# The last three head pairs in halves of 256 queries, and the projection's bias by TensorE

## The diff under test

Stages 29 to 31 are cut into six halves of 256 queries, in the order of HALVES (the first half of all three pairs is done before the second halves of pairs 30 and 31). A half has three score units: two of four key blocks and one of two, and its first unit needs no mask. Values and denominators of a half share one `ov` bank, so that halves alternate between two banks. Tile 12 is projected between the halves, after half 3, and its first layer norm stands among halves 4 and 5 in VectorE's program; tile 13's projection follows the last half. The bias of the projection of tiles 12 to 15 is added by one more matmul per half tile (`blk` with `bo`) instead of by GpSimd. The banks of the tail, the order of two transfers and the waits in front of the last four feed-forward products change with it. The stages up to 28 stay as they are. The diff is cut: removed loops that the new order replaces, and matching small edits, are left out.

```diff
+HALVES = ((29, 0), (29, 1), (30, 0), (31, 0), (30, 1), (31, 1))
...
+def half_units(h):
+
+    i = 2 * h
+    return [[(i + 2, 0, i, 2), (i + 3, 256, i, 2)],
+            [(i + 1, 0, i, 2), (i + 4, 256, i, 2)],
+            [(i, 0, i, 1), (i + 5, 128, i + 1, 1)]]
+
+
+def half_base(j):
+
+    return base(LATE) + 3 * j
...
-        d0 = ps("d0", [128, 512], F32)
-        d1 = ps("d1", [128, 512], F32)
+        d = ps("d", [128, 1024], F32)
+        d1, d0 = d[:, 0:512], d[:, 512:1024]
...
+        def proj_bank(t):
+
+            return [d, d, sc[0], sc[1]][t - TAIL]
+
+        def ffn_tail_bank(t):
+
+            return [d, sc[0], sc[1], d][t - TAIL]
...
+                        for i in range(t - 4, t if t < TAIL else t - 1):
...
+                if t == TAIL:
+                    i = TAIL - 1
+                    e.wait_ge(s_q8, i + 1)
+                    e.wait_ge(s_ffn, 2 * (i - 1))
+                    e.dma_start_transpose(
+                        out=q8T[i % 2].rearrange("p (k n) -> p k n", n=128),
+                        in_=q8[i % 2]).then_inc(s_tr[i % 2], 16)
...
-            s = LATE
-            scores(s, 0)
-            scores(s, 1)
-            pv(s - 1, 3)
-            pv(s - 1, 4)
-            scores(s, 2)
-            ffn(ffn_tile(s), 0)
+            def scores_half(k):
+                j, u = divmod(k - base(LATE), 3)
+                p, h = HALVES[j]
+                c = p % 8
+                if u == 0:
+                    e.wait_ge(s_qp, p + 1)
+                b = (k - base(LATE)) % 2
+                take("sc%d" % b)
+                for r, col, q0, nq in half_units(h)[u]:
+                    slot = (4 * (NG - 1) - 4 + r) % 8
+                    for i in range(2):
+                        m = e.matmul(sc[b][:, i * 512 + col:i * 512 + col + nq * 128],
+                                     kT[64 * i:64 * i + 64, c, slot * 128:(slot + 1) * 128],
+                                     qa[1][64 * i:64 * i + 64, c, q0 * 128:(q0 + nq) * 128],
+                                     start=True, stop=True)
+                m.then_inc(s_S, 1)
+                free["sc%d" % b] = (s_exp, k + 1)
+
+            def pv_half(k):
+                j, u = divmod(k - base(LATE), 3)
+                p, h = HALVES[j]
+                c = p % 8
+                if u == 0:
+
+                    e.wait_ge(s_at, LATE + max(j - 1, 0))
+                    e.wait_ge(s_exp, k + 1)
+                else:
+                    e.wait_ge(s_pm, base(LATE) + 2 * j + u)
+                for n, (r, col, q0, nq) in enumerate(half_units(h)[u]):
+                    slot = (4 * (NG - 1) - 4 + r) % 8
+                    first, last = u == 0 and n == 0, u == 2 and n == 1
+                    to = (q0 - 2 * h) * 128
+                    for b in range(2):
+                        for i in range(2):
+                            w = ones if b else vt[:, slot, c * 128 + 64 * i:c * 128 + 64 * i + 64]
+                            m = e.matmul(ov[j % 2][64 * i:64 * i + 64,
+                                                   256 * b + to:256 * b + to + nq * 128], w,
+                                         pT[k % 4][:, i * 512 + col:i * 512 + col + nq * 128],
+                                         start=first and b == 0, stop=last and b == 1,
+                                         skip_group_check=True)
+                m.then_inc(s_pv, 1)
+
+            def proj_half(t, hf):
+                bank = half(proj_bank(t), hf)
+                for k in range(8):
+                    if k == 7:
+                        e.matmul(bank, blk, half(bo, hf), start=False, stop=False)
+                    m = e.matmul(bank, qa[1][:, k, (t % 4) * 128:(t % 4 + 1) * 128],
+                                 half(wo[:, k], hf), start=(k == 0), stop=(k == 7))
+                m.then_inc(s_proj, 1)
+
+            k0 = base(LATE)
+            scores_half(k0)
+            pv(LATE - 1, 3)
+            scores_half(k0 + 1)
+            pv(LATE - 1, 4)
+            scores_half(k0 + 2)
+            ffn(9, 0)
+            pv_half(k0)
+            scores_half(k0 + 3)
+            pv_half(k0 + 1)
+            scores_half(k0 + 4)
             guard(NP - 1)
-            scores(s, 3)
-            pv(s, 0)
-            pv(s, 1)
-            scores(s, 4)
-            ffn(ffn_tile(s), 1)
+            ffn(9, 1)
+            pv_half(k0 + 2)
+            scores_half(k0 + 5)
+            pv_half(k0 + 3)
+            scores_half(k0 + 6)
             e.wait_ge(s_cr, NP)
             shift(NP - 1)
...
+            pv_half(k0 + 4)
+            scores_half(k0 + 7)
+            ffn(10, 0)
+            pv_half(k0 + 5)
+            scores_half(k0 + 8)
+            ffn(10, 1)
+            pv_half(k0 + 6)
+            scores_half(k0 + 9)
+            pv_half(k0 + 7)
+            scores_half(k0 + 10)
+            ffn(11, 0)
+            pv_half(k0 + 8)
+            scores_half(k0 + 11)
+            pv_half(k0 + 9)
+            scores_half(k0 + 12)
+            ffn(11, 1)
+            pv_half(k0 + 10)
+            scores_half(k0 + 13)
+            pv_half(k0 + 11)
+            scores_half(k0 + 14)
+            pv_half(k0 + 12)
+            scores_half(k0 + 15)
+            take("d1")
+            e.wait_ge(s_at, LATE + 4)
+            proj_half(TAIL, 0)
+            pv_half(k0 + 13)
+            scores_half(k0 + 16)
+            take("d0")
+            proj_half(TAIL, 1)
+            pv_half(k0 + 14)
+            scores_half(k0 + 17)
+            pv_half(k0 + 15)
+            pv_half(k0 + 16)
+            pv_half(k0 + 17)
 
             def ffn_tail(t):
                 e.wait_ge(s_q8e2, t - TAIL + 1)
-                e.wait_ge(s_h if t < TAIL + 2 else s_y, 2 * (t + 1 if t < TAIL + 2 else t - 2) + 2)
+                if t < TAIL + 3:
+                    e.wait_ge(s_h, 2 * (t + 1) + 2)
+                else:
+                    e.wait_ge(s_y, 2 * TAIL + 2)
                 for hf in range(2):
                     for k in range(8):
-                        m = e.matmul(half(sc[t % 2], hf), q8T[t % 2][:, k * 128:(k + 1) * 128],
+                        m = e.matmul(half(ffn_tail_bank(t), hf), q8T[t % 2][:, k * 128:(k + 1) * 128],
                                      half(wf[:, k], hf), start=(k == 0), stop=(k == 7))
                     m.then_inc(s_ffn, 1)
@@ -647,20 +721,15 @@
                                     q8[t % 2][:, k * 128:(k + 1) * 128], ident)
                 m.then_inc(s_q8T, 1)
 
-            take("d1")
-            e.wait_ge(s_at, NP - 1)
-            proj_part(d1, TAIL, 0, range(7))
-            for p, u in pv_units(NP, 0) + pv_units(NP, 1):
-                pv(p, u)
-            take("d0")
-            proj_part(d0, TAIL, 1, range(7))
-            e.wait_ge(s_at, NP)
-            proj_part(d1, TAIL, 0, [7])
-            proj_part(d0, TAIL, 1, [7])
-            e.wait_ge(s_exp, base(NP))
-            proj_tail(TAIL + 1)
-            proj_tail(TAIL + 2)
-            proj_tail(TAIL + 3)
+            e.wait_ge(s_h, 2 * TAIL + 2)
+            proj_half(TAIL + 1, 0)
+            proj_half(TAIL + 1, 1)
+            e.wait_ge(s_exp, half_base(6))
+            e.wait_ge(s_at, LATE + 6)
+            proj_half(TAIL + 2, 0)
+            proj_half(TAIL + 2, 1)
+            proj_half(TAIL + 3, 0)
+            proj_half(TAIL + 3, 1)
...
+            def attn_half(j):
+                p, h = HALVES[j]
+                e.wait_ge(s_rec, LATE + j + 1)
+                e.tensor_mul(qa[1][:, p % 8, 256 * h:256 * h + 256], ov[j % 2][:, 0:256],
+                             rec[:, 256 * (j % 2):256 * (j % 2) + 256]).then_inc(s_at, 1)
...
             def h_tail(t):
-                e.wait_ge(s_xb, t + 1)
+                e.wait_ge(s_xh[t % 4], 16 * (t // 4 + 1))
                 x = xh[t % 4]
-                if TAIL < t < TAIL + 3:
-                    e.wait_ge(s_proj, 2 * t + 2)
-                    e.tensor_add(x, sc[(t - TAIL - 1) % 2], x).then_inc(s_h, 2)
-                else:
-                    for hf in range(2):
-                        e.wait_ge(s_proj, 2 * t + hf + 1)
-                        e.tensor_add(half(x, hf), tail_bank(t, hf), half(x, hf)).then_inc(s_h, 1)
+                e.wait_ge(s_proj, 2 * t + 2)
+                e.tensor_add(x, proj_bank(t), x).then_inc(s_h, 2)
                 e.wait_ge(s_h, 2 * t + 2)
 
...
-            attn_out(NP - 1)
+            normalise(NP - 1)
+            attn_out(LATE - 1)
+            abs_max(11)
+            quant_scales(11)
+            second_norm(8)
+            quantise(11)
+            y_evict(9, 0)
+            guard_max(NP - 1)
+            attn_half(0)
+            y_evict(9, 1)
+            shift_queries(NP - 1)
+            y_evict(10, 0)
+            attn_half(1)
+            y_evict(10, 1)
+            second_norm(9)
+            attn_half(2)
+            y_evict(11, 0)
+            y_evict(11, 1)
+            attn_half(3)
+            second_norm(10)
             h_tail(TAIL)
             statistics(TAIL, s_mv)
```

(183 more changed lines are left out.)

8 lines of the change are left out of this document (removed).

## The program it belongs to

```python
# x: (8, 2048, 1024); 16 heads of 64; a causal window of 512
def attn(x):
    q, k, v = split(x @ W_qkv + b_qkv)
    q, k = layernorm(q), layernorm(k)              # over the 64 of each head
    scores = q @ k.T / 8
    scores[(col > row) | (row - col >= 512)] = -inf
    return (softmax(scores) @ v) @ W_out + b_out
def ffn(x):                                        # int8 weights, rounded activations
    x_norm = x * rsqrt(mean(x * x) + 1e-6)
    s = 127 / max(abs(x_norm))
    return (clip(round(x_norm * s)) / s) @ (w_int8 * weight_scale).T + bias
x = layernorm(x + attn(x))
x = layernorm(x + ffn(x))
```

## The kernel as it stood

| what | value |
|---|---|
| median of three runs (lowest to highest) | 514.61 us (514.59 to 514.8) |
| the profiled execution: its time; span of its slowest core | 514.48 us; 512.9 us |
| TensorE busy (matmuls) | 452.9 us, 88% |
| VectorE busy; ScalarE busy; GpSimd busy | 366.2 us; 366.3 us; 348.8 us |
| exponentials (L1085, 128x1024), mean of one | 1020 ns |
| busy in 445 to 455 us: TensorE, VectorE, ScalarE, GpSimd | 8.20, 4.86, 6.98, 7.02 us |
| busy in 455 to 465 us | 10.00, 4.96, 4.60, 5.56 us |
| busy in 465 to 475 us | 9.12, 7.80, 4.02, 4.29 us |
| busy in 475 to 485 us | 5.20, 8.99, 6.50, 4.25 us |
| granted clock of TensorE in 445 to 455, 465 to 475, 475 to 485 us | 0.91, 1.00, 0.78 |

### Profiler output for the unedited kernel

How to read it: one execution, slowest core, us unless ns; L and a number is a source line. 1 busy time by engine, 2 the same in 40 slices (tenths; PEclk the granted TensorE clock), 3 DMA queues, 4 the chain that set the end, 5 groups by cost and what they waited for, 6 DMA issues and landing times.

```text
span 512.9 us, 10653 instructions; the slowest of 8 cores (509.7 to 512.9 us)
## 1 busy us (share of the span) xinstructions
PE 452.9 (88%) x2994; PEld 201.4 (39%) x2994; DVE 366.2 (71%) x612; ACT 366.3 (71%) x503; POOL 348.8 (68%) x415
## 2 busy tenths in 40 slices
PE   0589788988999999999999999999999987989672
PEld 0233333434444444444444444444444433434231
DVE  3597677565566778866776788866677778755975
ACT  1566777766768888867778888866788887654563
POOL 0255897665777778877777777878777777655340
PEclk9989999999999999999999999999999999889798
DMA  8997698094000000632220000022220100332104
GB/s 227 309 267 226 126 234 154 12 156 81 1 2 1 22 15 8 104 104 84 83 84 1 22 22 23 7 97 84 83 83 1 23 22 22 103 127 80 42 0 165
DMA packets 20792, 42.42 MB, mean 83 GB/s; under 512 B 13568, under 2 KB 13824, under 8 KB 18688
## 3 DMA queue, kind: packets, MB, share of 16 engines
q1 hardware_dynamic: 19584, 32.82, 20.0%
q0 software_dynamic: 1152, 8.91, 10.7%
HBM read 39.11 MB, written 8.39 MB: 93 GB/s over the span
## 4 chain that ended last, share of the span: by engine, by line
PE 73%; issue 7%; DVE 7%; POOL 5%; ACT 4%; DMA 3%; SPq 1%; DVEq 0%; ACTq 0%; POOLq 0%
PE d L360 19%; PE ov L482 13%; PE d L426 9%; PE d L414 9%; PE d L438 8%; PE sc L455 7%; DMA wf_s<-wqk 3%; PE sc L637 3%; PE sc L383 2%; POOL bd L1328 2%; POOL sqk L1290 2%; PE d L391 2%; PE d L399 1%; DVE stats L964 1%; POOL pT L1302 1%
## 5 line engine op out<-in xcount | busy, mean ns | idle before, releaser
L1302 POOL TENSOR_TENSOR pT<-pT,cb_s 128x256 bf16<-128x256 bf16 x176 | 145.4, 843 | 70.2 <-ACT pT L1085 70.1
L1085 ACT ACTIVATE pT<-sc 128x1024 bf16<-128x1024 f32 x136 | 133.2, 1020 | 34.1 <-PE sc L455 21.2
L360 PE MATMUL d<-xT,wqk_s 128*128 128x512 bf16 x464 | 105.5, 379 | 5.9 <-DVE bo_s L911 3.2
L1328 POOL TENSOR_SCALAR bd<-kT,hv 128x63 bf16<-128x63 bf16 (+1 forms) x128 | 62.7, 502 | 39.2 <-DVE kT L722 39.2
L482 PE MATMUL ov<-pT,vt 128*64 128x512 bf16 (+1 forms) x448 | 67.3, 313 | 2.8 <-POOL pT L1302 2.2
L360 PEld LDWEIGHTS d<-xT,wqk_s 128*128 128x128 bf16 x464 | 43.1, 97 | 60.6 <-issue 12.9
L482 PE MATMUL ov<-pT,ones 128*64 128x512 bf16 (+1 forms) x448 | 60.8, 304 | 0.0
L414 PE MATMUL d<-wv_s,xT 128*128 128x512 bf16 x224 | 53.2, 380 | 0.0
L1074 ACT ACTIVATE lnv<-sc,hv 128x1024 f32<-128x1024 f32 x30 | 33.4, 1113 | 24.0 <-PE sc L383 23.4
L455 PE MATMUL sc<-qa,kT 64*128 64x512 bf16 (+1 forms) x448 | 47.4, 304 | 1.6 <-ACT pT L1085 1.5
L438 PE MATMUL d<-wf_s,q8T 128*128 128x512 bf16 x192 | 47.3, 390 | 0.1
(11 more groups left out here) (116 smaller groups left out, 737.8 us busy)
## 6 DMA issues: line engine op xcount, KB each, us to landing
xh<-x SPq DMA_DIRECT2D x16, 512.0 KB, 3.4
out<-xh SPq DMA_DIRECT2D x16, 512.0 KB, 2.7
xh<-wqk SPq DMA_DIRECT2D x4, 1024.0 KB, 10.9
wf_s<-wqk SPq DMA_DIRECT2D x4, 1024.0 KB, 14.1
xT<-xT POOLq DMA_DIRECT2D x3, 1024.0 KB, 10.7
wo_s<-xT SPq DMA_DIRECT2D x2, 1024.0 KB, 11.7
wo_s<-wv SPq DMA_DIRECT2D x4, 512.0 KB, 12.6
wo_s<-wo POOLq DMA_DIRECT2D x1, 2048.0 KB, 22.4
```

The lines of the kernel that those rows point to most:

```text
L360: m = e.matmul(z_bank(n, i), wqk[:, c, k, i * 128:(i + 1) * 128], xT[g % 2][:, k, :], start=(k == 0), stop=(k == 7))
L1085: e.activation(out=pT[k % 4], in_=sc[sc_index(p, u)], func=AF.Exp).then_inc(s_exp, 1)
L1302: return e.tensor_mul(both(t, c0, c1), both(t, c0, c1), mb)
L1328: m = e.tensor_scalar(out=dst[:, i0:i1, :], in0=src[:, at[i0]:at[i0] + i1 - i0, 0:NKEY], scalar1=gkh[h], scalar2=kaph[h], op0=ALU.mult, op ...
```

## Measured

Change in run time: +1.2%.

| | changed | before |
|---|---|---|
| median (lowest to highest) | 520.75 us (520.25 to 522.04) | 514.7 us (514.59 to 515.17) |
| profiled execution; span of its slowest core | 520.37 us; 518.8 us | 514.48 us; 512.9 us |
| TensorE busy | 450.0 us, 87% | 452.9 us, 88% |
| VectorE; ScalarE; GpSimd busy | 371.3; 367.8; 342.0 us | 366.2; 366.3; 348.8 us |

The ratio is 1.012, 95% interval 1.0099 to 1.014: the change makes the kernel slower.

The account below looks back on a forecast made before the run. TensorE, with holes, was taken to pace stages 29 to 31, and tile 12's chain the end. 3.5 us off in the halves and 2.5 us behind them take 514.6 to 508.6 us, 8 times in 10 between 505.0 and 512.5 us.

Parts of the forecast that it names:

- 3 to 4 us of 6.1 us come back in the halves: Stages 29 to 31: of TensorE's 6.1 us (holes 2.50, 1.36, 0.89; lower clock 1.35), 3 to 4 us saved.
- 2 to 3 us of net gain behind the last attention output: Tail: VectorE's tile 12 work (about 3 us) moves before the last half; after costs, 2 to 3 us gained.
- The bias matmuls cost 1.2 us: Projection bias on TensorE: about 0.2 us per matmul, 1.2 us for the six behind the halves, counted against the gain.
- Up to 2 us from the shorter hole ahead of tile 12's product: Tile 12's feed-forward product, 5.70 us after a hole: up to 2 us back, mostly taken by tile 13's rounding on VectorE.
- The strongest way to the other side: Halves: more, shorter links wait in order, several feed-forward products at lower clock, 1.35 us each; 517 us; slower overall 0.08.

## Review

### Why the prediction was wrong

The forecast was 508.6 us, 6 us faster; the change made it 520.75 us, 6 us slower. The main cause: the new order puts the second feed-forward half of tile 9 directly behind the guard product on TensorE, ahead of the scores and values that used to fill the time until its bank was free. TensorE stood there 2.42 to 4.00 us on the eight cores and then ran the product at the lower clock; on the profiled core ScalarE and GpSimd starved behind it for 4.77 and 5.08 us. Two runs show it from both sides. The kernel before, with only that product moved to the same place, took 520.9 us (ratio 1.0109), as long as the changed kernel (1.012). And in the changed kernel the hole was closed on all eight cores, by moving VectorE's eviction that frees the bank up and its rounding of tile 11, with ScalarE's pass for it, back. By the span averaged over the cores, the change had cost 6.6 us; of these, 1.9 us came back when GpSimd's last additions alone were put behind VectorE's roundings again, and 3.7 us more with the hole closed (ratio 1.0027). The last 1.0 us was not traced to a cause. That the one move cost the kernel before as much as the whole change is partly chance: its hole was only about 2 us long, but the slower product and longer waits for masks came on top.

- **3 to 4 us of 6.1 us come back in the halves.** This step failed. It summed the old holes and took the new order to have fewer, from the distance between scores and values alone; where the feed-forward products stand, and what VectorE does ahead of the evictions that free their bank, was not followed. The holes did not go away but changed places: 4.00, 2.17, 1.85 and 1.22 us against 2.50, 1.36 and 0.89 us before. The trace and the diff had it: in the kernel before, tile 9's second product began 3 us behind the guard product, with scores and values in between; in the diff nothing stands between the two. And without the new hole the step fails too: with it closed, TensorE still waited 2.2, 2.5 and 1.0 to 1.2 us on every core, together no less than in the old holes, and the stretch of the halves was not 3 to 4 us shorter than the stages before but 4.3 us longer (38.3 against 34.0 us, averaged over the cores), 3.3 us of it busy time of TensorE, part of that projection work of tiles 12 and 13 that lay behind it before.
- **2 to 3 us of net gain behind the last attention output.** Half right. The path to tile 12's product became 1.9 us shorter (16.9 to 15.0 us on the profiled cores). But the rest of the tail became 1.1 us longer, by one line of the diff that the prediction did not weigh: GpSimd's addition waited for ScalarE's pass instead of VectorE's rounding, ran beside that rounding and stretched three of them to 2.03, 1.61 and 2.44 us. With the old wait put back alone they took 0.69 us, the path 13.9 us and the rest 29.4 us: 3.0 and 0.4 us better than the kernel before, a little more than the term had; its size was about right.
- **The bias matmuls cost 1.2 us.** The matmul takes the 0.2 us forecast (463.86 to 464.07 us in the trace), but the sum took what it replaces as free: with the bias given back to GpSimd alone, the changed kernel took 523.13 us, 2.4 us more. Behind the addition a mask came late, and a VectorE pass beside it took 1.85 instead of 1.26 us. Other places for the additions were not tried, so what the matmuls save is not known.
- **Up to 2 us from the shorter hole ahead of tile 12's product.** They did not come: on the profiled cores the product took 6.11 us against 5.70 us, behind a hole of 1.86 us against 1.45 us.
- **The strongest way to the other side** was short links of halves that wait for each other, with the lower clock in several products, 517 us. The lower clock came, in the product behind the hole; the largest wait was not the halves' own. But with the hole closed the halves were still 4.3 us longer than the stages before, against 3.3 us that the path and the rest behind them won, and how much of the 4.3 us is such waiting was not isolated. So this way out is neither shown nor ruled out for that part.

### What to carry to other kernels

When instructions on an in-order engine change places, follow for each moved one which bank or buffer it needs, which instruction of which other engine frees that, and what this engine does ahead of it; work that stood ahead of it may have been what filled the wait. A product that comes 2 us too early on TensorE cost the kernel before 6 us here, because the engines that feed on what stands behind it starve as well. A wait that looks needlessly late (the addition after the rounding) can be what keeps two engines apart. And a stretch is better compared over all cores than on the slowest one of each kernel: there the halves seemed 6.6 us longer, on average they were 8.0 us longer.

### What the runs showed of the hardware

VectorE's pass over 128x1024 of f32 with two scalars per row (the second norm) took 0.80 us alone and 2.83 us when an addition of GpSimd of 2.12 us began at about the same time; the rounding of the same size took 0.69 us alone and up to 2.44 us. The trace books the delay as busy time of VectorE, not as a wait, so that it shows only in the mean of a line. The Trainium skill, SBUF — State Buffer, "Who interferes with whom", says that VectorE and GpSimd share a pair of ports, and that when VectorE runs in a mode that uses both its pairs, the one that issues second "fully blocks" until the other is done. The trace agrees on the blocking: the norm of 2.83 us and the roundings of 1.70, 2.03, 1.61 and 2.44 us each end 0.55 us behind the end of GpSimd's addition. Which of the two yields cannot be read from the starts in the trace: the norm of 2.83 us had begun 0.16 us ahead of the addition; on the changed kernel's profiled core it had begun 0.17 us ahead, was not delayed (0.80 us), and the addition took 2.61 us instead of 2.12 us.
